# Narrow attention: where SyncE's queue gathers the sums and places the shifts, against the loads of later groups

## The chip, the cores and the metric

The kernel runs on one core of one Trainium2 chip. The metric is the device time of one execution in microseconds. The kernel before took 1874.43 us (median of three runs, 1871.7 to 1874.88).

## The reference

`x` has 4 sequences of 512 tokens with 128 channels. It goes through eight residual blocks, each on a layer-normed `x`; all are computed in the one kernel:

```python
x = x + L0_attn_a(ln(x))    # wide attention: 16 heads of 64, grouped
x = x + L0_ffn(ln(x))
x = x + L0_attn_b(ln(x))    # narrow attention b: 16 heads, two softmaxes each, head width 8
x = x + L0_ffn(ln(x))
x = x + L1_attn_a(ln(x))    # linear attention, convolutions, MLP
x = x + L1_ffn(ln(x))       # 8 experts, all computed
x = x + L1_attn_b(ln(x))    # narrow attention c: 16 heads of 8, with a key mask
x = x + L1_ffn(ln(x))
```

The change lies in code that the narrow attentions b and c share. Of each of them this matters:

```python
# b                                             # c
A1 = Q1 @ K1.T * scaling                        scores = q @ k.T * scale
A2 = Q2 @ K2.T * scaling                        scores = where(key_mask, scores, -inf)
attn = softmax(A1) - lamb * softmax(A2)         attn = softmax(scores)
out = (attn @ V) @ Wo                           out = (attn @ v) @ wo.T + bo
```

## The kernel before

`class Narrow` holds both stages; `att_b` has 32 groups (`ng`), eight for each sequence, `att_c` 16, four for each sequence. A group is four heads (or four of the score maps of b) of one sequence with its 512 queries and 512 keys. It is worked in eight pairs (`PAIRS`): a pair is one 128-row block of two of the four heads. The queries and keys are split into three bf16 parts, written to HBM (`store`, L1038) and read back as stacked operands (`load`).

For each pair TensorE does two passes. **Pass 1** (L1156) multiplies queries by keys, and VectorE takes the row maxima from PSUM (L1294). When the eight maxima of a group are there, POOL negates them and splits them into two bf16 parts (L1394, L1396), VectorE transposes them (L1300), and SyncE writes them to HBM (`drop_shift`, L1061) and reads them back as rows of the operand tile `qs` (`place_shift`, L1067). **Pass 2** (L1168) computes the transposed scores with these rows stacked under the queries, so that the maxima are already subtracted, and ScalarE takes the exponential (L1281). The `values` matmuls (L1184) multiply by the values and by ones; outputs and sums of two groups gather in one PSUM bank.

After two groups ScalarE copies that bank (L1252, at the third pair of each even group from 2 on). SyncE gathers the sums into 128 partitions (`gather`, L1107); VectorE takes the reciprocal (L1304, in its order behind the seventh row maximum of the group); SyncE writes it to HBM (L1111), waits for that, and reads it back broadcast (L1116; both are `give`). POOL multiplies (L1366), and TensorE projects (L1199), in two halves behind the fifth and the seventh pair of the odd group.

Each engine runs its own written order and waits on semaphores. TensorE's order in group g, pair t: pass 2 of this pair, then pass 1 of the pair two groups on, then values. So the first pass 1 that reads group g+3 stands at the start of group g+1, and TensorE waits there until all DMAs of `load(g+3)` have landed:

```python
if n % PAIRS == 0:
    pe.wait_ge(self.s(f"got{m}"), self.at(f"got{m}", 16 * self.dmas * (g // 4 + 1)))
```

VectorE transposes the shifts of group g+1 behind the first row maximum of its own group g, which is that of group g+2. SyncE's order is a loop over g: `drop_shift(g+1)` (waits for that transpose), `load(g+3)` (four DMAs, L1049 and L1050; in c two more for the mask, L1054; it waits for pass 2 of group g-1), `place_shift(g+1)` (waits until the dropped shifts have landed; two DMAs), a `store` in the first groups (three DMAs; up to g = 7 in b and g = 3 in c), and in even groups from 2 on `gather` (waits for ScalarE's copy) and `give` (waits for the reciprocal). A DMA takes SyncE's time to issue; an instruction of SyncE that waits holds up all that stand behind it.

Of the kernel before, what the change touches and what calls it, by code (L numbers as in the profile page):

```python
# [75 lines left out]
def build(nc, wide_w, x_in, wts, cst, vec, moe_w, stack_n, out):  # L76
    wofs, wn = offsets(W_COLS)
    kofs, kn = offsets(K_COLS)
    with ExitStack() as ctx:
# [239 lines left out]
        def load_sp(sp):  # L319
            sp.dma_start(x_tok, x_in.rearrange("b (t p) c -> p (b t) c", p=P)).then_inc(sem("x_loaded"), 16)  # L320
            sp.dma_start(ksb[:, :], cst).then_inc(sem("const_loaded"), 16)
            sp.dma_start(vsb[:, :], vec).then_inc(sem("const_loaded"), 16)
            for g in range(HH):
                sp.dma_start(wide_q[g], wide_w[:, g * 2 * P:(g + 1) * 2 * P]).then_inc(sem("wide_loaded"), 16)
            sp.dma_start(wide_k, wide_w[:, HH * 2 * P:HH * 2 * P + HH * DA]).then_inc(sem("wide_loaded"), 16)
            sp.dma_start(wsb[:, :], wts).then_inc(sem("weights_loaded"), 16)
            sp.dma_start(moe[:, :, :, :], moe_w).then_inc(sem("moe_loaded"), 16)
            sp.wait_ge(sem("x_loaded"), 16)
            sp.wait_ge(sem("const_loaded"), 32)
# [447 lines left out]
        def a_pool(pool):  # L777
# [18 lines left out]
            for g in range(NGA):  # L796
                for u in range(UNITS):
# [6 lines left out]
                    if u % 4 == 3:  # L804
# [3 lines left out]
                            .then_inc(sem("moe_split"), 1)  # L808

        def a_sp(sp):  # L810
            def shift(g):

# [36 lines left out]
            for m in range(2):  # L849
                att_b.rows(sp, m)  # L850
# [7 lines left out]
        class Narrow:  # L858
# [225 lines left out]
            def sp(self, sp):  # L1084

                late = self.np // 2
                if not self.masked:
                    sp.wait_ge(self.s("rows"), self.at("rows", 256))
                    for idx in range(0, 2):
                        self.store(sp, idx)  # L1090
                    self.load(sp, 0)
                    for idx in range(2, 4):
                        self.store(sp, idx)
                    self.load(sp, 1)
                else:
                    self.drop_mask(sp, 3, B)
                for idx in range(2 * self.tensors, 3 * self.tensors):
                    self.store(sp, idx)
                self.drop_shift(sp, 0)
                for idx in range(3 * self.tensors, late):  # L1100
                    self.store(sp, idx)
                self.place_shift(sp, 0)
                self.load(sp, 2)

                def gather(q):
                    sp.wait_ge(self.s("oset"), self.at("oset", q + 1))
                    sp.dma_start(rsum_n, osum_n[D8:P:16, q % 2, :]).then_inc(self.s("gath"), 16)  # L1107

                def give(q):
                    sp.wait_ge(self.s("rec"), self.at("rec", q + 1))  # L1110
                    sp.dma_start(n_rec.rearrange("j (c k) -> (j c) k", k=2 * UNITS), rsum_n) \  # L1111
                        .then_inc(self.s("recput"), 16)
                    sp.wait_ge(self.s("recput"), self.at("recput", 16 * (q + 1)))
                    if q >= 1:
                        sp.wait_ge(self.s("norm"), self.at("norm", q))
                    sp.dma_start(n_inv, n_rec.unsqueeze(1).broadcast_to([2 * HH, 16, T])) \  # L1116
                        .then_inc(self.s("recgot"), 16)

                for g in range(self.ng):
                    if g + 1 < self.ng:  # L1120
                        self.drop_shift(sp, g + 1)
                    if g + 3 < self.ng:
                        self.load(sp, g + 3)
                    if g + 1 < self.ng:
                        self.place_shift(sp, g + 1)
                    if g < self.np - late:
                        self.store(sp, late + g)
                    if g >= 2 and g % 2 == 0:
                        gather(g // 2 - 1)
                        give(g // 2 - 1)  # L1130
                gather(self.ng // 2 - 1)
                give(self.ng // 2 - 1)
# [1169 lines left out]
```

## Time and profile before

| | before |
|---|---|
| median of the runs | 1874.43 us |
| profiled execution | 1871.31 us, span 1869.5 us |
| TensorE busy | 1696.0 us, 91% |
| VectorE busy | 1243.7 us, 67% |
| ScalarE busy | 1008.6 us, 54% |
| POOL busy | 743.1 us, 40% |
| granted TensorE clock, mean | 0.966 |

The span is the time from the first to the last instruction of the profiled execution. Busy shares are means over stages with different limits: stage b's groups run from about 533 to 926 us of the span, stage c's from about 1370 to 1577. PE is TensorE's matmuls, PEld its weight loads, DVE is VectorE, ACT ScalarE, SPq the queue of SyncE, whose rows are the issue of DMAs and not their transfer.

### The profile page before, as it was taken

Reading aid. Unit: us, or ns where it says so; the run is one execution under the profiler, and the core shown is the slowest. Engines: PE = TensorE matmul, PEld = TensorE weight load, DVE = VectorE, ACT = ScalarE, POOL = GpSimd, SP = SyncE. Lnnn points to the kernel's source line nnn. Section 1 sums busy time; section 2 is a strip of 40 time slices with the busy share of each in tenths; the row PEclk is TensorE's granted clock in tenths of the full one; section 3 lists DMA queues with packets and bytes.
Section 4 is the critical chain, followed back from the end, with each engine's and each line's share of the span. In section 5 each row is a group of like instructions: output and inputs, shape, how many; then the busy total and the mean of one; then the engine's idle time right before and its main releaser. Section 6 shows DMA issues by size and latency. Waiting matters only on the chain. (4 is left out here: it accounts for less than half of the span.)

```text
span 1869.5 us, 29576 instructions
## 1 busy us (share of the span) xinstructions
PE 1696.0 (91%) x10820; PEld 665.7 (36%) x10930; DVE 1243.7 (67%) x1613; ACT 1008.6 (54%) x1434; POOL 743.1 (40%) x879
## 2 busy tenths in 40 slices
PE   6999999998868899999888889999969997899998
PEld 2343444433322222222234344444422222444443
DVE  4676777675469888989477355555568991565554
ACT  4466556555557777877775532323437775223222
POOL 1477777778421111111103045555520111455554
PEclk8899999999989999999989989999979998899999
DMA  5000011001143321111000011111213110111011
GB/s 238 2 25 23 17 25 25 14 25 25 35 134 114 117 76 54 52 59 52 21 1 1 0 36 32 31 34 37 65 53 119 53 58 15 36 34 33 29 34 34
DMA packets 74220, 87.28 MB, mean 47 GB/s; under 512 B 27400, under 2 KB 50320, under 8 KB 73840
## 3 DMA queue, kind: packets, MB, share of 16 engines
q1 hardware_dynamic: 74096, 85.61, 14.7%
q8 instruction: 80, 1.31, 0.3%
q14 instruction: 44, 0.36, 0.1%
HBM read 63.81 MB, written 21.11 MB: 45 GB/s over the span
## 5 line engine op out<-in xcount | busy, mean ns | idle before, releaser
L1294 DVE TENSOR_REDUCE mx_n<-ps 128x2 f32<-128x1024 f32 x384 | 453.2, 1212 | 48.9 <-PE ps L1156 46.4
L2104 POOL TENSOR_TENSOR arena<-pbuf 128x512 bf16<-128x512 f32 x256 | 290.0, 1134 | 257.0 <-DVE pbuf L2049 256.9
L1985 ACT ACTIVATE pbuf<-ps 128x512 f32<-128x512 f32 x256 | 152.8, 597 | 372.9 <-PE ps L1906 364.3
L802 POOL TENSOR_TENSOR arena<-pbuf 128x512 bf16<-128x512 f32 x256 | 266.5, 1054 | 136.3 <-ACT pbuf L615 136.3
L2049 DVE TENSOR_TENSOR pbuf<-pbuf,ps 128x512 f32<-128x512 f32 x256 | 175.3, 685 | 205.6 <-PE ps L1906 160.5
L1281 ACT ACTIVATE pbuf<-ps 128x1024 f32<-128x1024 f32 x258 | 263.2, 1026 | 75.6 <-PE ps L1168 65.1
L1906 PE MATMUL ps<-arena,moe 128*128 128x512 bf16 (+1 forms) x751 | 283.7, 378 | 0.8
L655 DVE TENSOR_REDUCE mx<-ps 128x1 f32<-128x512 f32 x256 | 174.1, 686 | 114.5 <-PE ps L439 112.9
L615 ACT ACTIVATE pbuf<-ps 128x512 f32<-128x512 f32 x256 | 151.7, 596 | 182.2 <-PE ps L499 180.8
L1156 PE MATMUL ps<-arena 50*128 50x512 bf16 x768 | 153.1, 395 | 23.0 <-DMA arena<-n_k 11.3
L1184 PE MATMUL ps<-pbuf,arena 128*32 128x256 f32 x2064 | 166.3, 395 | 4.3 <-ACT sq L1252 4.1
L1168 PE MATMUL ps<-arena 58*128 58x512 bf16 x768 | 151.0, 390 | 12.3 <-DVE mx_n L1294 11.9
L1281 ACT ACTIVATE arena<-ps 128x1024 f32<-128x1024 f32 x126 | 128.7, 1026 | 37.3 <-PE ps L1168 32.3
L1394 POOL TENSOR_SCALAR shift_n<-mx_n 128x16 bf16<-128x16 f32 x48 | 12.8, 267 | 341.2 <-DVE mx_n L1294 341.2
L439 PE MATMUL ps<-arena 66*128 66x512 bf16 x256 | 101.3, 396 | 10.0 <-issue 5.7
L1906 PEld LDWEIGHTS ps<-arena,moe 128*128 128x128 bf16 x768 | 74.8, 97 | 99.6 <-issue 0.6
L1904 PE MATMUL ps<-pbuf,moe 128*128 128x512 bf16 x251 | 97.4, 388 | 4.3 <-POOL arena L2104 4.0
L1904 PE MATMUL ps<-xn,moe 128*128 (+1 forms) x251 | 97.2, 387 | 3.1 <-DVE pbuf L2049 2.8
L1905 PE MATMUL ps<-xn,moe 128*128 (+1 forms) x255 | 99.1, 388 | 0.6 <-issue 0.5
L1904 PE MATMUL ps<-std,moe 128*128 128x512 bf16 x248 | 96.0, 387 | 3.4 <-DVE arena L2027 3.0
L499 PE MATMUL ps<-arena 66*128 66x512 bf16 x256 | 97.4, 381 | 1.7 <-ACT pbuf L615 0.6
L1168 PEld LDWEIGHTS ps<-arena 58*128 58x128 bf16 x768 | 36.8, 92 | 170.2 <-DVE mx_n L1294 86.6
(266 smaller groups left out, 2659.1 us busy)
## 6 DMA issues: line engine op xcount, KB each, us to landing
arena<-e_w SPq DMA_DIRECT2D x62, 256.0 KB, 3.1
arena<-n_q SPq DMA_DIRECT2D x96, 96.0 KB
arena<-n_k SPq DMA_DIRECT2D x96, 96.0 KB
std<-a_rec SPq DMA_DIRECT2D x32, 256.0 KB, 3.9
moe<-moe_w SPq DMA_DIRECT2D x1, 6144.0 KB, 23.9
std<-n_rec SPq DMA_DIRECT2D x24, 256.0 KB
n_q<-arena SPq DMA_DIRECT2D x8, 384.0 KB, 3.0
n_k<-arena SPq DMA_DIRECT2D x8, 384.0 KB, 3.1
```

What stands on the lines that cost most here:

```text
L655: nc.vector.reduce_max(mx[:, i * HH + h:i * HH + h + 1], score[n % 2], AX.X).then_inc(sem("a_max"), 1)
L802: nc.gpsimd.tensor_tensor(p_low[n % P_SLOTS], p_all[n % P_SLOTS], parts(p_all[n % P_SLOTS])[:, :, 1], ALU.subtract).then_inc(sem("a_rest"), 1)
L1156: last = nc.tensor.matmul(bank[:, j, :], qs[m][r, p, i * P:(i + 1) * P], ks[m][r, p, :], start=True, stop=True)
L1168: last = nc.tensor.matmul(bank[:, j, :], ks[m][r, p, i * P:(i + 1) * P], qs[m][r, p, :], start=True, stop=True)
L1184: last = nc.tensor.matmul(n_o[32 * h:32 * h + 32, q], vn[g % 4][:, i, h, :], self.weights(g, i)[:, h, q], start=(i == 0 and g % 2 == 0 and ...
L1281: nc.scalar.activation(self.weights(g, i)[:, 2 * p:2 * p + 2, :], self.slot("a", n), ACT.Exp, scale=D8 ** -0.5) \
L1294: nc.vector.reduce_max(mx_n[:, g % 2, at:at + 2], self.slot("d", n), AX.X).then_inc(self.s("max"), 1)
L1904: nc.tensor.matmul(bank, expert(kind, e, f, 1), hi, start=start, stop=False)
L1906: return nc.tensor.matmul(bank, expert(kind, e, f, 1), lo, start=False, stop=stop)
L1985: nc.scalar.activation(gate_sb[n % 4], g_bank[n % 2], ACT.Silu).then_inc(sem("e_silu"), 1)
L2049: nc.vector.tensor_tensor(hid[n % 4], gate_sb[n % 4], u_bank[n % 2], ALU.mult) \
L2104: nc.gpsimd.tensor_tensor(hid_rest[n % 4], hid[n % 4], parts(hid[n % 4])[:, :, 1], ALU.subtract) \
```

## The change

In SyncE's loop `place_shift` moves ahead of `load`, in all groups. In even groups from 2 on `gather` moves from behind the store to just behind `drop_shift`, ahead of `place_shift` and `load`. `give` stays where it was. No instruction is added or removed, and no other engine's order changes.

```diff
                 for g in range(self.ng):
                     if g + 1 < self.ng:
                         self.drop_shift(sp, g + 1)
+                    if g >= 2 and g % 2 == 0:
+                        gather(g // 2 - 1)
+                    if g + 1 < self.ng:
+                        self.place_shift(sp, g + 1)
                     if g + 3 < self.ng:
                         self.load(sp, g + 3)
-                    if g + 1 < self.ng:
-                        self.place_shift(sp, g + 1)
                     if g < self.np - late:
                         self.store(sp, late + g)
                     if g >= 2 and g % 2 == 0:
-                        gather(g // 2 - 1)
                         give(g // 2 - 1)
                 gather(self.ng // 2 - 1)
                 give(self.ng // 2 - 1)
```

## Rows read from the trace of the kernel before

**Rows 1.** The page, part 4: the chain that ended last, by line.
```profile
POOL arena L2104 8%; DVE mx_n L1294 2%; PE ps L1184 1%; PE ps L1168 1%; PE ps L1156 1%; PE ps L1199 1%; DMA rsum_n<-sq 1%; PE ps L1905 1%; PE ps L1904 1%; PE ps L1906 1%; POOL std L1366 0%; PE ps L952 0%; PE ps L245 0%; SPq L1049 0%; SPq L1050 0%
```

**Rows 2.** Waits in 584:898 (b), then 1410:1540 (c): us in total, times, longest.
```profile
DVE rsum_n L1304 <- DMA rsum_n<-sq: 7.9, 7, 2.2
...
DVE rsum_n L1304 <- DMA rsum_n<-sq: 3.0, 4, 2.0
```

**Rows 3.** Timeline, SyncE, group 14 of b: start us, us, engine line op.
```profile
728.43 0.58 SPq L1061 DMA_DIRECT2D n_sh<-turned  x1
729.11 0.71 SPq L1049 DMA_DIRECT2D arena<-n_q  x1
...
732.07 0.82 SPq L1067 DMA_DIRECT2D arena<-n_sh  x2
732.93 0.68 SPq L1107 DMA_DIRECT2D rsum_n<-sq  x1
```

**Rows 4.** The same timeline, the other engines; idle time and releaser in brackets.
```profile
729.99 0.60 ACT L1252 ACTIVATE sq<-ps 128x512 f32<-128x512 f32 x1
...
735.53 0.35 DVE L1304 RECIPROCAL rsum_n<-rsum_n 128x32 f32<-128x32 f32 x1
735.80 2.37 DVE L1294 TENSOR_REDUCE mx_n<-ps 128x2 f32<-128x1024 f32 x2
...
736.45 0.39 PE L1156 MATMUL ps<-arena 50*128 50x512 bf16 x2
...
738.09 0.20 DVE L1300 STREAM_TRANSPOSE turned<-shift_n 128x32 bf16<-128x32 bf16 x1
```

**Rows 5.** Timeline, SyncE and TensorE, the first load of b.
```profile
527.17 0.84 SPq L1049 DMA_DIRECT2D arena<-n_q  x1
...
533.43 0.61 PE L1156 MATMUL ps<-arena 50*128 50x512 bf16 x2 [11.31 <-DMA arena<-n_k]
```

**Rows 6.** Windows: stretch, length, engines, then PEclk, DMA share and GB/s.
```profile
735.00:735.50 0.50, 0.50 (x4) 0.10 (x2) 0.50 (x1) 0.38 (x2) 0.00 (x0) 1.00 0.00 0
```

**Rows 7.** Timeline, SyncE, group 30 of b, which has no load.
```profile
898.68 0.56 SPq L1061 DMA_DIRECT2D n_sh<-turned  x1
900.64 0.61 SPq L1067 DMA_DIRECT2D arena<-n_sh  x2
```

**Rows 8.** Timeline, SyncE, group 6 of c.
```profile
1465.03 0.72 SPq L1049 DMA_DIRECT2D arena<-n_q  x1
...
1468.77 0.61 SPq L1067 DMA_DIRECT2D arena<-n_sh  x2
```

**Rows 9.** Timeline: pass-1 starts around odd group 17, then T and start of group 1.
```profile
757.57 0.39 PE L1156 MATMUL ps<-arena 50*128 50x512 bf16 x2
...
768.69 0.39 PE L1156 MATMUL ps<-arena 50*128 50x512 bf16 x2
...
583.43 0.56 SPq L1061 DMA_DIRECT2D n_sh<-turned  x1
...
591.26 0.39 PE L1156 MATMUL ps<-arena 50*128 50x512 bf16 x2
```

**Rows 10.** Timeline, SyncE: T of groups 8 and 28 of b, 2 and 12 of c.
```profile
663.90 0.58 SPq L1061 DMA_DIRECT2D n_sh<-turned  x1
...
878.15 0.58 SPq L1061 DMA_DIRECT2D n_sh<-turned  x1
...
1418.90 0.57 SPq L1061 DMA_DIRECT2D n_sh<-turned  x1
...
1527.93 0.58 SPq L1061 DMA_DIRECT2D n_sh<-turned  x1
```

**Rows 11.** Timeline, SyncE and DVE, group 4 of b: drop, gather, reciprocal.
```profile
617.06 0.56 SPq L1061 DMA_DIRECT2D n_sh<-turned  x1
...
623.20 1.02 SPq L1107 DMA_DIRECT2D rsum_n<-sq  x1
...
626.04 0.35 DVE L1304 RECIPROCAL rsum_n<-rsum_n 128x32 f32<-128x32 f32 x1 [1.80 <-DMA rsum_n<-sq]
```

## The prediction

> **What bounds the kernel now.** I read the chain of waits first. It says that POOL at L2104 (the experts) holds 8% of the span and that the narrow stages' row maxima (L1294) and matmuls (L1168, L1156, L1184) follow in small shares [rows 1]; this change can only act in the two narrow stages, b (32 groups) and c (16). There I read the waits. At the reciprocal L1304, DVE waits for the gathered sums: 7.9 us in 7 waits in the body of b, 3.0 us in 4 in c [rows 2]. That is what the new order attacks.
>
> Then the timeline of one quiet group, g = 14 of b. T is the time at which SyncE issues `drop_shift(g+1)`; here T = 728.43. SyncE's queue reads: drop at T, four load DMAs from T+0.68, the placing of the shifts at T+3.64 (so 0.74 of the queue for each load DMA), the gather at T+4.50 [rows 3]. The sums are ready long before the gather: ScalarE's copy ends at 729.99 + 0.60, T+2.16. The reciprocal runs from T+7.10 to T+7.45 with no wait marked, the give behind it; and TensorE's first matmul that reads group g+3 (pass 1, L1156) starts at 736.45, T+8.02; the row maximum behind it (the second of the two from 735.80) starts about 0.5 later, and VectorE's transpose for the next group's T follows at 738.09, T+9.66 [rows 4]; T itself comes 0.2 behind it. So in a quiet group the gather has slack and the load has a deadline: T+8.0. It is TensorE's order that sets it: pass 1 of group g+3 sits at the start of group g+1, and everything behind it on TensorE (the values, pass 2, the projections) waits with it.
>
> **What a load costs.** Nothing hides the first load of stage b, so it is the price of one: first DMA issued at 527.17, TensorE released at 533.43 after 11.31 us idle: 6.26 us from first issue to matmul [rows 5]. In the quiet group the DMA engines are silent by 735.0, 5.9 us after the first issue [rows 6]. I take 5.95 to the matmul for a steady group; bounds 5.5 (the last of four issues at +2.2, and a shorter tail if the placing and the gather no longer follow it) and 6.5 (the row of 6.26 with a little contention). Today's quiet slack is 0.68 + 5.95 = 6.63 against 8.02: 1.4 us.
>
> At this place the Trainium skill, "DMA: Bandwidth & Descriptors", section "Anatomy of one DMA — SWDGE (gpsimd) path", fits a DMA as about 2.0 us plus its bytes over 436 GB/s, some 2.2 us for one of 96 KB. By it the last load DMA would land 2.2 us after its own issue, nearly in time, and the sum would be rival A's. The trace disagrees: 6.26 us from the first issue [rows 5], less three issues of 0.74 [rows 3], leaves 4.0 for the last one.
>
> **The change, even groups (g = 2, 4, ...).** Nothing is added or removed: the same DMAs in another order on one queue. The gather now stands right behind the drop, so SyncE stops there until the sums are ready, T+2.16. Queued behind that waiting instruction are the placing, the load of g+3, a store where there is one, and the give. Gather T+2.18, 0.70 until the next issue; placing T+2.9 (its data, the landed drop, is there: rows 7 have the drop at 898.68 and the placing released at 900.64, 1.96 later), 0.86 for its two DMAs; load from T+3.75 instead of T+0.68. It is ready at 3.75 + 5.95 = T+9.70; TensorE wants it at T+8.02. Stall 1.7 us. The row maximum follows 0.5 later and the next T some 1.4 after that (today 8.02, 8.5 and 9.9): the even group lasts 11.6 instead of 9.9. The gather gains 2.3 us that nobody needs in a quiet group. The give isn't later: the queue is through the load at T+3.75 + 2.96 = T+6.7, the reciprocal is ready at T+7.45.
>
> In c the load has two mask DMAs more, but they take no longer to land in the trace (first issue at 1465.03, placing only at 1468.77 behind six DMAs [rows 8]), and the placing is 0.2 shorter; load from T+3.55, ready at T+9.5, stall 1.5; the queue is through the load 3.74 later, at T+7.3, just before the reciprocal's 7.45.
>
> **Odd groups** (and g = 0). The placing goes ahead of the load, and so the wait for the landed drop (1.96 [rows 7]) does too. Load from T+2.8 in b, T+2.6 in c, ready at T+8.75 and T+8.55. An odd group also carries two projections: its pass-1 starts run from 757.57 to 768.69, 11.12 us [rows 9], against 9.9 in an even one; counted from T, which lies 1.9 behind the first of them, the deadline is T+9.2: hidden, with 0.4 to spare. Only g = 1 has no projection: 583.43 and 591.26 give a deadline of T+7.83 [rows 9], so it stalls 0.95 in b and 0.75 in c.
>
> **Sum.** A steady pair of groups becomes 9.70 + 11.1 (pass 1 to pass 1, no wait for the normalisation left because TensorE comes 1.7 later) + 1.87 = 22.67 in b, 22.5 in c.
> - b, g = 8 to 26: ten pairs took 878.15 − 663.90 = 214.25 [rows 10]; 226.7 now: +12.4.
> - b, g = 28: even half only, +1.7.
> - b, g = 2, 4, 6: here a store of 1.6 stands ahead of the gather, and DVE waits for the sums: T = 617.06, gather at 623.20, reciprocal at 626.04 after 1.80 idle [rows 11]. T of g = 4 to T of g = 8 is 46.84 [rows 10, 11], 23.4 a pair, and becomes 22.67 plus about 0.2, since the give is now behind load and store (T+8.4, still before today's 9.33, the end of that reciprocal): −0.6 for each of these and −1 for g = 2: −2.2.
> - b, g = 1: +0.95. g = 30 (no load; gather 0.5 earlier): −0.5. Stage b: +12.4.
> - c, g = 2 to 10: five pairs took 1527.93 − 1418.90 = 109.03 [rows 10]; 112.5 now: +3.5. g = 12: +1.2; g = 1: +0.75; g = 14: −0.5. Stage c: +4.9.
>
> Together +17.3. Every term assumes that no slack swallows a stall, so I take +16. The profiled execution took 1871.31 us (span 1869.5 and 1.8 around it); it becomes 1887.3. It stands 3.1 below the median 1874.43 of the runs shown, so the forecast for a median is 1890.
>
> **Rivals.**
> A. The load lands in time and the DVE waits go: faster. Gain 7.9 + 3.0 + 2 × 0.5 = 11.9: 1862. For it: the waits in rows 2 are real and lie on the chain in the busy groups. Against it: it needs a load from T+3.75 ready by T+8.0, 4.3 us, against the 5.9 to 6.26 seen. It decides from there: a load of 4.9 us would leave 0.65 of stall in 20 even groups and cancel the 12 gained.
> B. The stall is there but swallowed: TensorE makes up for it in the odd half (norm waits gone, slots free), and it comes out within 0.2%, 1871 to 1878. Against it: an odd half without norm wait still takes 11.12 [rows 9], so only about 0.2 to 0.5 a pair can come back; that is in the sum.
> C. Odd loads are late too. If a load takes 6.5, each odd group (19 with a load) misses by up to 0.1 to 0.3 and each even one by 0.55 more: 20 × 0.55 + 19 × 0.2 = +15 on top, 1905. For it: placing and load are now near the previous give's transfers. Against: the steady loads end within 5.9.
> D. The change does nothing, as the queue would wait for the drop at the same place anyway: no, the load needs no drop, and today it starts 0.68 behind T.
>
> **Chances.** The forecast 0.73, C 0.08, A 0.11, B 0.08. The likeliest case's own range is 1880 to 1900 (20 even groups times 0.45 us of load time either way, −9 and +11). The range for all reaches down to B and half way to C: 1873 to 1900. By the bound of 0.2% (3.7 us, what a measurement of this kernel can tell from no change): slower 0.82 (the forecast, C and a corner of B), within 0.07, faster 0.11.
>
> **What would show it.** In the trace of after: the gather at T+2.2; the first load DMA at T+3.75 (b) and T+3.55 (c) in even groups, T+2.8 and T+2.6 in odd ones; TensorE's L1156 waiting for the load about 1.7 us once in every even group, a new row "PE ps L1156 <- DMA arena<-n_k" (or n_q, n_mask) of 25 to 35 us over some 20 waits; VectorE's idle time at L1294 growing by about as much, while its L1304 waits shrink to the four at the stages' ends; even groups of 11.6 us, odd ones of 11.1. The forecast is wrong if L1156 shows no wait for a load, or if the pairs stay at 21.4 in spite of it.

## The result: 2.6% slower

The changed kernel takes 1926.84 us (median of 4, 1921.0 to 1932.6) against 1874.66 us for the kernel before beside it: ratio 1.0263, 95% interval 1.0232 to 1.0294. It is slower, as forecast, by three times as much: 52 us where 16 were forecast, and outside the range of 1873 to 1900.

The page of the kernel after, part 1, then part 4 (the chain by line, which answers to [rows 1]), then three rows of part 5: line, engine, tiles, shapes, count, then busy us, mean ns of one, and the idle time before them with what ended it. Two lines were added above them, so L1294 of before is L1296, L1156 is L1158, L1168 is L1170.

```profile
span 1919.2 us, 29576 instructions
...
PE 1709.1 (89%) x10820; PEld 659.5 (34%) x10930; DVE 1247.7 (65%) x1613; ACT 1008.3 (53%) x1434; POOL 744.2 (39%) x879
...
POOL arena L2106 7%; PE ps L1186 3%; PE ps L1170 1%; DMA arena<-n_mask 1%; PE ps L1158 1%; DVE mx_n L1296 1%; SPq L1050 1%; PE ps L1907 1%; PE ps L1906 1%; PE ps L1908 1%; PE ps L1201 1%; SPq L1049 0%; PE ps L952 0%; PE ps L245 0%; ACT sq L1254 0%
...
L1296 DVE TENSOR_REDUCE mx_n<-ps 128x2 f32<-128x1024 f32 x384 | 457.8, 1215 | 111.0 <-PE ps L1158 106.9
...
L1158 PE MATMUL ps<-arena 50*128 50x512 bf16 x768 | 158.7, 410 | 72.1 <-DMA arena<-n_k 44.9
```

Transfers of loads (`arena<-n_mask`) and SyncE's load issues (L1050) are now on the chain. The waits in the stretch of both narrow stages (560:1610) give the sizes: who waited for what, us in total, times, longest.

```profile
DVE mx_n L1296 <- PE ps L1158: 99.5, 123, 3.1
...
PE ps L1158 <- DMA arena<-n_k: 33.8, 22, 2.8
...
PE ps L1158 <- DMA arena<-n_mask: 16.9, 10, 2.6
```

TensorE waits 50.7 us in 32 places for a load; before, in the same stages, 0.6 us once. The waits at the reciprocal in the bodies of the stages [rows 2] are gone. One quiet group answers to [rows 3, 4]: group 14 of b, T = 743.80, timeline of all engines.

```profile
743.80 0.56 SPq L1061 DMA_DIRECT2D n_sh<-turned  x1
...
745.36 0.60 ACT L1254 ACTIVATE sq<-ps 128x512 f32<-128x512 f32 x1
...
745.98 0.66 SPq L1107 DMA_DIRECT2D rsum_n<-sq  x1
...
746.68 0.82 SPq L1067 DMA_DIRECT2D arena<-n_sh  x2
...
747.61 0.74 SPq L1049 DMA_DIRECT2D arena<-n_q  x1
...
750.90 0.34 DVE L1306 RECIPROCAL rsum_n<-rsum_n 128x32 f32<-128x32 f32 x1
...
751.27 0.35 SPq L1111 DMA_DIRECT2D n_rec<-rsum_n  x1
...
753.19 0.39 PE L1158 MATMUL ps<-arena 50*128 50x512 bf16 x2 [1.32 <-DMA arena<-n_k]
```

The gather goes at T+2.18, the load at T+3.81, the reciprocal runs at T+7.10, and TensorE starts on the new group at T+9.39 instead of T+8.02. That is the forecast chain within 0.3 us (2.18, 3.75, 7.10, 9.70), and this group lasts 11.26 (11.6 forecast). So the mechanism is there. What is missing from the sum shows when the stages are cut at their T's (`after_again`, a second profile of the same kernel, and `filled` were run side by side and are explained below):

| stretch (T to T) | before | forecast | after | `after_again` | `filled` |
|---|---|---|---|---|---|
| b, g = 2 to 8 (stores) | 70.8 | 68.6 | 78.1 | 75.8 | 76.1 |
| b, g = 8 to 28 | 214.3 | 226.7 | 235.8 | 236.0 | 227.6 |
| b, g = 28 to 30 | 20.5 | 22.2 | 23.2 | 21.8 | 21.6 |
| c, g = 2 to 12 | 109.0 | 112.5 | 125.0 | 120.9 | 120.3 |
| c, g = 12 to 14 | 21.3 | 22.5 | 24.0 | 23.4 | 22.5 |

Summed over the stretches the forecast was 34 us short of this profiled execution, and three of them carry 31: the steady part of b (9.1 over), the store groups of b (9.5 over), and c (12.5 over).

### The profile page after: what moved, and what is told of

Same layout as the page of the kernel before. It is cut to its first block and busy times, and to the rows that moved or that the text cites. A ratio compares the mean times of both kernels' runs of the same rounds, so it can differ in the third digit from the quotient of the medians.

```text
span 1919.2 us, 29576 instructions
## 1 busy us (share of the span) xinstructions
PE 1709.1 (89%) x10820; PEld 659.5 (34%) x10930; DVE 1247.7 (65%) x1613; ACT 1008.3 (53%) x1434; POOL 744.2 (39%) x879
## 5 line engine op out<-in xcount | busy, mean ns | idle before, releaser
L1296 DVE TENSOR_REDUCE mx_n<-ps 128x2 f32<-128x1024 f32 x384 | 457.8, 1215 | 111.0 <-PE ps L1158 106.9
L1158 PE MATMUL ps<-arena 50*128 50x512 bf16 x768 | 158.7, 410 | 72.1 <-DMA arena<-n_k 44.9
L1186 PE MATMUL ps<-pbuf,arena 128*32 128x256 f32 x2064 | 176.7, 417 | 4.3 <-ACT sq L1254 4.1
L1170 PE MATMUL ps<-arena 58*128 58x512 bf16 x768 | 156.7, 405 | 4.9 <-DVE mx_n L1296 4.8
L1906 PE MATMUL ps<-std,moe 128*128 128x512 bf16 x248 | 96.9, 391 | 3.4 <-DVE arena L2029 3.0
L1907 PE MATMUL ps<-std,moe 128*128 128x512 bf16 x249 | 97.2, 391 | 0.5
```

The lines of the kernel that those rows point to most:

```text
L1158: last = nc.tensor.matmul(bank[:, j, :], qs[m][r, p, i * P:(i + 1) * P], ks[m][r, p, :], start=True, stop=True)
L1170: last = nc.tensor.matmul(bank[:, j, :], ks[m][r, p, i * P:(i + 1) * P], qs[m][r, p, :], start=True, stop=True)
L1186: last = nc.tensor.matmul(n_o[32 * h:32 * h + 32, q], vn[g % 4][:, i, h, :], self.weights(g, i)[:, h, q], start=(i == 0 and g % 2 == 0 and ...
L1296: nc.vector.reduce_max(mx_n[:, g % 2, at:at + 2], self.slot("d", n), AX.X).then_inc(self.s("max"), 1)
L1906: nc.tensor.matmul(bank, expert(kind, e, f, 1), hi, start=start, stop=False)
L1907: nc.tensor.matmul(bank, expert(kind, e, f, 0), hi, start=False, stop=False)
```

## Experiments

All times are medians beside runs of the kernel before on the same chip; "before" is the kernel before. `after_again`, `filled`, `gather_only` and `place_only` ran side by side.

**after_again: the change once more.**

> The changed kernel once more, beside the others on one chip. Both theories: 1.023 to 1.029 of the kernel before. Theory 1 (stall and clock): TensorE's stall for the late load, about 2.2 us in 20 even groups, is only part of the loss; each such stall lets the granted clock fall to 1.2 GHz more often, and the matmuls then run slower for some microseconds. In the trace of after, 174 us of the span are at half clock against 130 before. Theory 2 (transfers): the clock is incidental; the rest of the loss is that loads, the dropped shifts and the written reciprocals land later when the queue is ordered this way (load 6.2 to 6.8 us instead of 5.95).

Measured: 1917.23 us against 1873.33, ratio 1.0238 (1.0209 to 1.0266). Mean granted clock 0.951 of 1916.2 us; before it was 0.966. Time at half clock is 2 × (1 − mean) × span: 188 us here, 173 in the first run of the change, 127 before.

**What a late load does to the clock.** In group 22 of b in the changed kernel one load is late by 2.8 us. Timeline of TensorE:

```profile
843.38 0.39 PE L1170 MATMUL ps<-arena 58*128 58x512 bf16 x2
...
846.60 0.61 PE L1158 MATMUL ps<-arena 50*128 50x512 bf16 x2 [2.82 <-DMA arena<-n_k]
...
847.13 1.08 PE L1186 MATMUL ps<-pbuf,arena 128*32 128x256 f32 x8
...
853.07 0.64 PE L1186 MATMUL ps<-arena 128*32 128x256 f32 x8
```

Windows of the same stretch (stretch, length, busy time of PE, PEld, DVE, ACT, POOL, then granted clock, DMA share, GB/s):

```profile
843.00:846.30 3.30, 0.78 (x10) 0.10 (x2) 1.23 (x2) 1.61 (x2) 0.49 (x2) 0.99 0.33 96
846.30:853.10 6.80, 6.50 (x42) 1.14 (x42) 3.79 (x4) 2.39 (x3) 1.62 (x3) 0.50 0.16 46
853.10:857.00 3.90, 3.89 (x40) 1.24 (x38) 3.32 (x3) 2.81 (x4) 0.00 (x0) 1.00 0.32 102
```

TensorE idles until 846.6; the granted clock is 0.50 (1.2 GHz) from 846.3 to 853.1, and the eight values matmuls take 1.08 us instead of 0.64 until it is back at 2.4 GHz. The stall is paid, and then a second bill behind it. In the steady stretch of b the mean granted clock is 1.00 before and 0.96 after; in c (g = 2 to 12) 0.98 and 0.90. Windows, before:

```profile
663.90:878.15 214.25, 205.71 (x1964) 60.91 (x1960) 193.31 (x194) 168.29 (x171) 29.60 (x90) 1.00 0.19 56
1418.90:1527.93 109.03, 104.05 (x984) 30.43 (x980) 97.13 (x98) 84.08 (x86) 13.60 (x35) 0.98 0.22 70
```

And after:

```profile
672.28:908.04 235.76, 212.70 (x1964) 59.66 (x1960) 194.87 (x194) 168.35 (x171) 29.57 (x90) 0.96 0.17 51
1450.57:1575.59 125.02, 111.41 (x984) 29.99 (x980) 98.41 (x98) 84.08 (x86) 13.57 (x35) 0.90 0.20 61
```

**filled: the stall filled with matmuls.**

```diff
+                    if n % PAIRS == 0 and g % 2 == 1 and g >= 5:
+                        bank = take("d", n)
+                        for _ in range(4):
+                            for j in range(2):
+                                r = slice(64 * j, 64 * j + ROWS6 + 2)
+                                nc.tensor.matmul(bank[:, j, :], qs[(g - 1) % 4][r, 0, 0:P], ks[(g - 1) % 4][r, 0, :],
+                                                 start=True, stop=True)
                         pe.wait_ge(self.s(f"got{m}"), ...)
... # every other pair as before
```

> The changed kernel, with eight pass-1 matmuls on the operands of the group before, put in front of the wait for the load at the start of each odd group from 5 on; they write the bank that the real matmuls then overwrite, so the result is the same. At 0.21 us each they fill about 1.7 us of the stall and add next to nothing to it. Theory 1: the stall stays, the extra half-clock stretches (44 us more than before) mostly go, and the time falls from 1925 to about 1905. Theory 2: no gain, 1925, or up to 10 us more where a load lands earlier than the filling ends.

Measured: 1904.18 us, 1.0172 (1.0142 to 1.0202), 13 us below after_again beside it, with work added. The granted clock in the steady stretch of b is back at 1.00, in c at 0.97, and half-clock time is 122 us (0.968 of 1899.8). Windows, steady b and c:

```profile
669.92:897.52 227.60, 214.01 (x2044) 62.88 (x2040) 193.84 (x194) 168.12 (x171) 29.45 (x90) 1.00 0.17 52
1438.80:1559.09 120.29, 109.75 (x1024) 31.34 (x1020) 97.63 (x98) 84.00 (x86) 13.53 (x35) 0.97 0.21 63
```

Theory 1 predicted the direction and about two thirds of the size (20 forecast, 13 measured). With the clock held, ten steady pairs of b take 227.6 us, 22.76 each: the forecast's bare stall sum was 22.67. Against after_again beside it that is 8.4 us less, and the load itself is no earlier, so this is the clock and not the transfer. It is the only stretch where the filling shows so much: the store groups take 76.1 beside 75.8, and c 120.3 beside 120.9, though c's granted clock rose from 0.93 to 0.97. The first profile of the change is 2 us slower in the store groups and 4 in c than the second, so "after" less "filled" would say too much of the clock there.

**filled_before: the control.** The same matmuls in the kernel before.

> The kernel before with the eight filling matmuls of the run filled. Here there is no stall to fill, so they cost their own time at 20 places, 8 x 0.21 = 1.7 us each, 34 us if TensorE sets the pace throughout: 1890 to 1908. This is the control: if the filling were good for the clock by itself, without a stall to bridge, this kernel would be no slower than 1880.

Measured: 1877.52 us, 1.002 (0.9999 to 1.0041). The expectation of 1890 to 1908 missed: the eight matmuls take 1.04 us, not 1.7, because the two halves of the rows run side by side: they are four pairs, each starting some 0.22 us behind the one before. And part of their cost replaces a wait. The timeline (T of groups 14, 15 and 16, and the filling between them):

```profile
728.82 0.58 SPq L1061 DMA_DIRECT2D n_sh<-turned  x1
...
736.74 1.04 PE L1156 MATMUL ps<-arena 50*128 50x512 bf16 x8
...
739.48 0.55 SPq L1061 DMA_DIRECT2D n_sh<-turned  x1
...
750.43 0.58 SPq L1061 DMA_DIRECT2D n_sh<-turned  x1
```

Its groups 14 and 15 take 10.66 and 10.95, 21.6 together, against 21.12 before (9.89 and 11.23). By the expectation's own criterion ("no slower than 1880") it has to be seen whether the filling helps the clock by itself: the granted clock is 0.965 of 1882.0 us, 132 us at half clock, no less than the 127 before. It doesn't. Where there is no stall it gains nothing; where there is one it saves a part of what the clock would take.

**gather_only and place_only: the halves of the change.**

```diff
# gather_only                                    # place_only
                         self.drop_shift(...)                            self.drop_shift(...)
+                    gather(g // 2 - 1)          +                    self.place_shift(sp, g + 1)
                     self.load(sp, g + 3)                             self.load(sp, g + 3)
                     self.place_shift(sp, g + 1) -                    self.place_shift(sp, g + 1)
                     self.store(...)                                  self.store(...)
-                    gather(g // 2 - 1)                               gather(g // 2 - 1)
```

> Only the gather is moved (drop, gather, load, place, store, give). In even groups the load starts at T+2.9 instead of T+0.68, so it is ready near T+9.1 against a deadline of 8.02: 1.1 us of stall in 20 groups, odd groups as before, the waits at the reciprocal (11 us) gone. Stalls alone: 1874 + 22 - 12 = 1884. Theory 1 adds half of the extra half-clock time, about 10 us: 1890 to 1900. Theory 2: 1884 to 1890, with the half-clock time of before (130 us).

Measured: 1905.24, 1.0171 (1.0144 to 1.0198). TensorE does stall, but in front of another operand. Timeline of its group 14, T = 738.41:

```profile
740.59 0.66 SPq L1107 DMA_DIRECT2D rsum_n<-sq  x1
...
741.36 0.72 SPq L1049 DMA_DIRECT2D arena<-n_q  x1
...
744.34 0.81 SPq L1067 DMA_DIRECT2D arena<-n_sh  x2
...
747.90 0.39 PE L1170 MATMUL ps<-arena 58*128 58x512 bf16 x2 [1.75 <-DMA arena<-n_sh]
```

Placed behind the load, the shifts land behind it, 3.6 us after their issue. Pass 2 of the next group, just ahead of pass 1, wants them earlier than the load: 35.1 us of waits in 20 places. I had put the load's deadline at T+8.0 and given the shifts none; they have one at about T+7.7 (747.90 less the wait of 1.75). The result lies above what either theory gave, and 171 us are at half clock (0.955 of 1903.4), which speaks for Theory 1's part.

> Only the placing is moved (drop, place, load, store, gather, give). Both even and odd loads start at T+2.8; ready at T+8.8 to T+9.3. Even groups stall 0.8 to 1.3 us (deadline 8.02), odd ones not; the gather goes from T+4.5 to T+6.6, where the reciprocal (T+7.1) waits for it some 1.2 us, which overlaps with the same groups. Stalls alone: 1895. With Theory 1, 1900 to 1910, and more half-clock time than 130 us; Theory 2 keeps 130 us at half clock.

Measured: 1921.32, 1.0258 (1.0233 to 1.0283), worse than expected and by itself as large a loss as the whole change beside it (48 us against 44). The loads are late, in even groups and, less, in odd ones (26.0 us of TensorE waits in 33 places), and since the gather stands behind it VectorE waits for the sums as well (82.0 us at the reciprocal with the stages' ends, 49.3 before). So the two halves don't add: +32 and +48 alone, +44 together; in the changed kernel the moved gather takes away the second wait (37.7 us, all at the stages' ends).

**wait_only: the wait without the gather.**

```diff
                         self.drop_shift(sp, g + 1)
+                    if g >= 2 and g % 2 == 0:
+                        sp.wait_ge(self.s("oset"), self.at("oset", g // 2))
                         self.load(sp, g + 3)
```

> The order of the kernel before (drop, load, place, store, gather, give), with one wait added in even groups from 2 on: behind the drop SyncE waits for ScalarE's copy of the sums, as it does in the changed kernel, but the gather itself stays behind the store. If the wait is what costs: load from T+2.2, ready at T+8.3, deadline 8.02: little stall for the load, but the placing ends at T+5.1 and 7.1 us of landing is due for it too; the gather is issued at T+6.0 and the reciprocal waits 1.3 us for it: about 1895. If the moved gather's own transfers were what costs (its 128 small pieces ahead of the load), this kernel would be at 1874 to 1880.

Measured: 1911.61, 1.0201 (1.0167 to 1.0235). The wait for ScalarE's copy, put ahead of the load, costs 39 us with no transfer moved ahead, more than the moved gather did (32 us), so the gather's own 128 pieces are not needed to explain the loss. It was expected at 1895; the excess has the same shape as in gather_only: 18.3 us of TensorE waits for the placed shifts, and VectorE's waits at the reciprocal up from 49.3 to 78.9. In its steady stretch of b the granted clock stays at 1.00, and the stretch still takes 230.7 us instead of 214.3: late transfers cost their time without the clock too. This is what the Trainium skill says in "DMA: Bandwidth & Descriptors", section "Anatomy of one DMA — SWDGE (gpsimd) path": the wait for a semaphore happens on the sequencer that issues, before dispatch, and the DMA engines wait for none. The trace agrees: what stands behind the wait isn't issued until T+2.18.

**store_last: the store behind the give.** The changed kernel, `give` ahead of `store`.

> The changed kernel with the store behind the give. In the groups 2, 4 and 6 of b the changed kernel's trace has T of g = 2 to T of g = 8 at 78.1 us, against 70.8 before and 68.6 forecast. If the store's 1.6 us of issue and its 384 KB ahead of the reciprocals' write make the give, the next drop and the next load late, this stretch shrinks by 3 to 6 us and the time to about 1914. If the load's lateness alone makes the loss there, it stays at 78 us and at 1918 or more, as each next drop is now behind the store.

Measured: 1926.03, 1.0302 (1.0267 to 1.0336). The gain did not come; the second branch did: no better than the changed kernel (1.0263 and 1.0238), and T of g = 2 to T of g = 8 at 79.6 us. The changed kernel's trace of group 4 shows the place (SyncE):

```profile
620.32 0.56 SPq L1061 DMA_DIRECT2D n_sh<-turned  x1
...
627.17 1.64 SPq L1038 DMA_DIRECT2D n_q<-arena  x3
...
628.85 1.35 SPq L1111 DMA_DIRECT2D n_rec<-rsum_n  x1
...
632.92 0.64 SPq L1116 DMA_DIRECT2D std<-n_rec  x1
633.66 0.56 SPq L1061 DMA_DIRECT2D n_sh<-turned  x1
```

The write of the reciprocals is issued at T+8.5, as forecast (8.4), but it takes 4.1 us until SyncE can go on, queued behind a load and a store that are both still in flight. Before, it took 2.3 us in this group and 1.5 in group 14. SyncE then sits in the give until 633.6, while VectorE's transpose for the next drop has ended at 632.68: the drop is 1.0 us late, and the group lasts 13.3 instead of the 11.6 to 12 of my sum. In store_last the write of group 4 has no store ahead of it:

```profile
626.67 0.36 SPq L1111 DMA_DIRECT2D n_rec<-rsum_n  x1
629.06 0.63 SPq L1116 DMA_DIRECT2D std<-n_rec  x1
```

It takes 2.4 us, so the store ahead of it was part of the 4.1. But the store now stands ahead of the next drop, the next load is issued at T+5.6 instead of T+4.0, and TensorE waits 2.1 us for it in the odd group. The delay has only moved.

In c the same write comes behind the six load DMAs (group 8, T = 1525.30):

```profile
1529.11 0.74 SPq L1049 DMA_DIRECT2D arena<-n_q  x1
...
1532.91 0.36 SPq L1111 DMA_DIRECT2D n_rec<-rsum_n  x1
...
1535.74 0.61 PE L1158 MATMUL ps<-arena 50*128 50x512 bf16 x2 [2.38 <-DMA arena<-n_mask]
1535.90 0.64 SPq L1116 DMA_DIRECT2D std<-n_rec  x1
```

Load to matmul is 6.63 us here, not 5.95, and the write takes 3.0. But here the write costs nothing: SyncE is through at 1536.54, and the next drop (1537.83) follows VectorE's transpose by 0.03 us, as it does in all of c except behind g = 2 (0.7 late). In sum SyncE waits 48.9 us in 23 places for `n_rec`, 25.4 in 23 before; only where a drop is held up, in the store groups, is that time lost.

**early_after_load and load_first_again: the gather behind the load.**

```diff
                     drop_shift; load
+                    gather          # even groups from 2 on
                     place_shift; store
-                    gather
                     give
```

> Order drop, load, gather, place, store, give: the load keeps its place at T+0.68, the gather goes to T+3.65, ahead of the placing and the store. Theory 1: no load is late, so no stall and no extra half-clock time; the reciprocal's waits go, 11 us in all, and about as much comes off in the three store groups of b and the one of c: 1862 to 1868. Rival: the saved waits only move to the projection (norm wait) or to the placed shifts, which now land 0.7 later: 1874.

> The order drop, load, gather, place, store, give once more, in five rounds beside the two that split the load: 0.989 to 0.993 of the kernel before, as in its first run, and the half-clock time no longer than before (130 us). Under the rival that its first run was luck of the clock, 0.994 to 1.0.

Measured: 1856.18, 0.9913 (0.9893 to 0.9934), and again 1859.04, 0.9933 (0.991 to 0.9956), at the edge of what was expected the second time: faster than before, the first time by a little more than expected. In group 4 (T = 612.99) the load keeps its place, the gather passes only the placing and the store, and the reciprocal runs at T+7.11 without a wait (T+8.98 before [rows 11]):

```profile
613.66 0.74 SPq L1049 DMA_DIRECT2D arena<-n_q  x1
...
616.65 0.65 SPq L1107 DMA_DIRECT2D rsum_n<-sq  x1
617.34 0.82 SPq L1067 DMA_DIRECT2D arena<-n_sh  x2
```

**early_recip: the reciprocal one row maximum earlier.** As the last, with `if t == 5` for `if t == 6` at VectorE's reciprocal.

> As early_after_load, and VectorE takes the reciprocal behind the sixth row maximum of an even group instead of the seventh. The sums gathered from T+3.65 land near T+5.7, the sixth row maximum ends near T+5.9, so the whole chain reciprocal, give, POOL's product starts 1.2 us earlier and the projection no longer waits (0.2 to 0.7 us in each odd group of the kernel before): another 3 to 8 us below early_after_load. Rival: VectorE now waits for the gather at the earlier place, and the result is no better than early_after_load, or worse by up to 5 us.

Measured: 1867.23, 0.9973 (0.9953 to 0.9992): the rival, and worse than it said, 11 us above early_after_load where it allowed 5. The odd groups did fall to 10.8 us (730.51 to 741.30), but VectorE waits for the gather, which takes 3.0 us to land behind a whole load.

```profile
702.19 0.65 SPq L1107 DMA_DIRECT2D rsum_n<-sq  x1
...
705.21 0.35 DVE L1306 RECIPROCAL rsum_n<-rsum_n 128x32 f32<-128x32 f32 x1 [0.62 <-DMA rsum_n<-sq]
```

**split_load and split_load_recip: the gather inside the load.** `load` takes the gather as a function to call between its first two and last two DMAs; the second kernel has the early reciprocal too.

> As load_first_again, with the gather between the first two and the last two of the load's DMAs, at T+2.2, the moment the sums are ready. The load then ends 0.7 later, near T+7.3, still ahead of the deadline of 8.02. The reciprocal keeps its place at T+7.1 and nothing else starts earlier, so the time is that of load_first_again within 0.3%. If a load's time grows with what is queued among its DMAs (6.0 to 6.8 us in the changed kernel's c), some groups pass the deadline and it is 3 to 10 us slower.

> As split_load, with the reciprocal behind the sixth row maximum (T+5.8). In early_recip the gather queued behind the whole load landed only near T+6.9, 3.2 us after its issue, and VectorE waited 0.8 to 1.4 us in each even group. Here it goes behind half a load and should land near T+5.0 to 5.5: no wait, and the give 1.2 us earlier, so that odd groups fall from 11.3 to 10.8 us as they did in early_recip: 8 to 10 us below load_first_again. If the gather still waits for the load's transfers, it equals early_recip, 1860 to 1870.

Measured: split_load 1856.21, 0.9916 (0.9888 to 0.9943), the same as load_first_again, as expected; split_load_recip 1850.78, 0.9893 (0.9865 to 0.9921). The gather now leaves at T+2.20, and VectorE finds the sums there:

```profile
697.17 0.59 SPq L1063 DMA_DIRECT2D n_sh<-turned  x1
...
698.62 0.69 SPq L1052 DMA_DIRECT2D arena<-n_k  x1
699.37 0.65 SPq L1109 DMA_DIRECT2D rsum_n<-sq  x1
700.06 0.69 SPq L1051 DMA_DIRECT2D arena<-n_q  x1
...
703.13 0.34 DVE L1309 RECIPROCAL rsum_n<-rsum_n 128x32 f32<-128x32 f32 x1
```

It is the fastest of all, 1.1% below the kernel before; its six runs (1849.1 to 1855.3) and the eight of load_first_again beside it (1855.0 to 1863.5) hardly overlap, though the intervals of the two ratios do.

## Why the prediction was right and where it was wrong

- **Direction and mechanism: right.** The gather stops SyncE until T+2.16, the load goes at T+3.8, TensorE wants it at T+8.0 and waits. Rival A (the load in time) needed 4.3 us for a load; it took 5.6 us or more. Rival B (swallowed) fell too: with the clock held (`filled`) the odd halves of steady b came down from 11.4 to 11.1 us on average, the 0.3 that the sum had for them, and not the 1.6 that the even halves lost.
- **The bare stall of a steady pair in b: right,** 22.67 forecast, 22.76 measured once the clock is held (`filled`).
- **Missing term: the clock.** This is the step that failed in steady b: 9 us over, of which the filling gave 8.4 back. The sum counted each stall once and TensorE's pace behind it as unchanged ("11.1, pass 1 to pass 1"). In the changed kernel 173 to 188 us of the span are at 1.2 GHz, against 127 before; filling the stalls took that to 122 and gave 13 of the 44 us back (after_again). In c it is open how much the clock costs: 24 us of the stretch are at half clock and its odd groups take 12.6 instead of 11.1, but the filling took only 0.6 us off the stretch, as the odd groups got shorter and the even ones longer. The profile of before had a hint that I didn't price: both stages start with a stall for the first load (11.31 us [rows 5]) and a low clock behind it (that matmul pair takes 0.61 us, the one in [rows 4] 0.39). The Trainium skill, "TensorE: Matmul & The Clock Gate", section "HAM oscillation — how this bites in real kernels", describes the pattern (each step ends in a wait for a DMA, and the clock is throttled at the start of the next) and prices it at half the throttled time. The trace agrees with the pattern (0.50 for 6.8 us behind the stall of 2.8 in group 22). By that price, an estimate, the 66 us between after_again and filled would be 33 us; 13 were measured, with 1 us of matmuls put into each of 20 stalls.
- **"The give isn't later": wrong in the store groups.** It is the step behind their −2.2 (+7.3 measured). Its issue was at the forecast time; what I left at 1.5 us was how long its write takes to land behind a load and a store issued just before it, 3.9 to 4.3, and SyncE waits for it ahead of the next drop. That held up three drops by 1.0 to 1.1 us. The rest of the 9.5 us reads from the trace as longer even stalls (2.1 to 2.6 instead of 1.7) and stalls in the odd groups; no run isolates these from one another, and `filled` leaves 7.5.
- **c: the load's time and the odd groups, not the give.** c took +16.0 instead of +3.5. Its five even stalls were 1.7 to 2.6 us instead of 1.5, 4.0 more in sum, and its odd groups 1.5 longer each than the 11.1 of the sum (11.5 before) though they hardly wait for a load. `filled` leaves 7.8 of the 12.5 us; which part of them is the clock's and which the transfers' stays open.
- **Load time: 5.95 holds in steady b** (5.6 to 6.5 from first issue to matmul); in c's even groups it was 6.0 to 6.9, and in the second profile 5.9 to 6.4. The Trainium skill's fit that the prediction set beside it, in "DMA: Bandwidth & Descriptors", section "Anatomy of one DMA — SWDGE (gpsimd) path", is by that title one for DMAs that GpSimd issues, and these are SyncE's; the sum didn't use it. For c I took "no longer to land" from the issue rows [rows 8], which show no landing.
- **Odd groups: hidden, as forecast, in steady b,** but for waits of 0.2 to 0.8 us in three of ten. In the store groups they were not (0.6 to 1.5 us of idle ahead of pass 1): the shifts could be placed only 3.1 to 3.4 us after the drop instead of 1.96, right behind the give, so the load went at T+4.0. g = 1 cost 1.8 us in b and 1.2 in c, where 0.95 and 0.75 were forecast.
- **Range.** It covered only the load's own time. Rival C (odd loads late too) was the nearest in size, not in cause.

## What to carry to other kernels

On a queue that one engine issues in order, a wait moved forward is paid by the tightest deadline behind it, so list for each DMA when its data is wanted (here: shifts T+7.7, load T+8.0, sums T+7.1) and put first what is wanted soonest for its length; the sums wanted at T+7.1 need 2 to 3 us, the load wanted at T+8.0 needs 6. A stall of TensorE has to be priced for itself and, where the clock falls behind it, a second time: 8 us in steady b here, none there with the shorter waits of wait_only. And a short DMA takes longer the more is in flight ahead of it: move it to where the queue is empty, or between the parts of the long one, as the fastest kernel here does.

## What the runs showed of the hardware

- A 16 KB gather took 3.0 us from issue to use behind a load of 384 KB; at the end of stage c before, with nothing large ahead, 1.9 (1551.82 to 1553.73). The placed shifts took 3.6 behind a load. The write of 16 KB that SyncE waits for took 1.5, 3.0 behind a load of six DMAs, 4.1 behind a load and a store.
- Eight matmuls of 50 rows by 512 columns, alternating between rows 0 and 64 of the array, took 1.04 us in all, and 768 of them, each 0.41 us long, kept TensorE busy for 158.7 us: two run side by side.
- With stalls of TensorE of 1.2 to 2.8 us once in a pair of groups (22 to 26 us) the mean granted clock was 0.90 and 0.93 in c and 0.96 and 0.94 in b (two profiles); with 1 us of each stall filled it was 0.97 and 1.00. With waits of 0.4 to 1.4 us for the placed shifts (wait_only) it stayed at 1.00 in b.
